# Inverse root in three linked steps, weights scaled by a sum of row maxima, TensorE streaming through the prologue, scan head shared with GpSimd

## The chip, the cores and the metric

The kernel runs on all 8 cores of one Trainium2 chip. Each core works on one image of the batch of eight, and the cores exchange nothing. The metric is the device time in microseconds (us) of the slowest core. A core has five engines: TensorE (PE in the profile; its weight loads are PEld), VectorE (DVE), ScalarE (ACT), GpSimd (POOL) and SyncE (SP), which issues all the transfers here. An engine works through its own list of instructions in order; between engines there are semaphores.

## The reference, cut to what matters

```python
def _L0_conv_ref(X, Wq, bq, Wk, bk, Wv, bv):      # 3x3, dilation 2
    q, k, v = _conv_same(X, Wq, bq), _conv_same(X, Wk, bk), _conv_same(X, Wv, bv)
    attn = jax.nn.softmax(jnp.einsum('bhqf,bhkf->bhqk', q, k), axis=-1)
    return jnp.einsum('bhqk,bhkf->bhqf', attn, v)  # attention within a row of the image

def _L1_conv_ref(inputs, w, b):                    # columns from the last to the first
    def step(h, xcol):
        g = jax.nn.relu(conv_col(xcol + h) + b)    # 5 taps along H
        return (g, g)
    _, gs = jax.lax.scan(step, h0, xs)

def _gn(v, G=32, eps=1e-05):                       # one mean and variance per channel
    return (v - m) / jnp.sqrt(s + eps)

x = x + _L0_conv_ref(_gn(x), ...)                  # x: (8, 64, 128, 32), f32
x = x + _L1_conv_ref(_gn(x), ...)
```

Biases are drawn small and not zero. Each core has one image of 64 rows, 128 columns and 32 channels.

## The kernel before

**First normalisation (prologue).** `xo` holds the image with (row mod 4, channel) on the 128 partitions and comes in five transfers. VectorE takes statistics of each piece as it lands (`stats1`, L720). `last_parts` spreads the last of them over four columns per partition, `gather(0)` on TensorE (L917) adds the partitions of a channel by a matmul with the 0/1 matrix `same`, and `gathered` (L624) combines them into mean and variance, in `gst`. ScalarE takes the square root (`root`, L482), and then loads its table for exp (L488), which takes it 1.28 us. `inverse_root` on VectorE makes 1/sqrt(var + eps) from it: a reciprocal, and one Newton step to mend ScalarE's approximation. Four instructions follow each other there, each waiting for the one before (`link` adds such a wait). Then come the shifts `bi1f` (first group), `bi1` and `bi1l` (last group), and `gn1_ok` lets ScalarE normalise (`normalise`).

**Scaling of the weights.** Products are taken in f16 with a high and a low part for each operand, so the weights are scaled to use the range. `weights_max` (L673, L675) gives the largest absolute weight of each partition, `weights_top` and `weights_diag` with a transpose (L1054) and a matmul with ones (L1057) on TensorE bring the maximum over all partitions to every partition, and `weight_scales` makes the scale. `split_weights` makes `wh` and `wlo` from it, and then VectorE makes the low part `xl` of the normalised input (`lo`, L752).

**TensorE in the prologue.** `keep_warm(count)` issues matmuls of 128x128 by 128x512 whose result is never read (L923), with `xl[3]`, which holds zeros. `WARM = (9, 2, 2, 1, 2)` are the counts at five places; the first is ahead of `gather(0)`.

**Attention.** The image is worked off in 8 groups of 8 rows. Per group: `conv_qk` (nine matmuls, L943: high by high, low weights by high, high weights by low input), `conv_v`, `scores` for the row maxima, `shifted_scores` (L1001 high by high, L1006 with `kl`, L1011 for the shift), exp on ScalarE (L515, L516), `values`, `to_rows`. The keys and the low parts need another half of the partitions: SyncE moves them by transfers within on-chip memory (`move`, L276 to L280). `shifted_scores` waits for all four transfers of low parts (`lo_moved`). The order on each engine is written out by hand in its `step`.

**Second normalisation and scan.** After the last group the statistics are gathered again (`gathered(1)`, `inverse_root(1, sc2[:])`, `bi2`, `gn2_ok`), and then a scan runs over the 128 columns. Step n needs step n-1. The columns are worked in chunks of 16, and the accumulators of a chunk lie in four PSUM banks (q = 0 to 3, column n in bank n mod 4). `fill_high` and `fill_low` put the input's share into a bank (7 matmuls a bank, L1110), `high_step` and `corrections` add the products with the state (L1157). VectorE makes the state's high part in `high_part` (L868) and its low part in `low_part` (L877), alternating. The share of chunk 0 lies ahead of the scan: VectorE makes `xrh`, one half of `xlh`, then `xr32` and `xrl` (L881 to L889), ScalarE one half of `xlh` and both halves of `xl32` (`inputs(0)`, L535), GpSimd `xll` (`split_x(0)`, L409). Afterwards ScalarE makes the inputs of a chunk two chunks ahead, and GpSimd their low parts; chunk 1 is filled in from step 6 on, three matmuls a step.

## Time and profile before

| | before |
|---|---|
| median of 3 runs | 140.97 us (140.73 to 141.10) |
| profiled execution | 141.2 us |
| its span (slowest core, core 1) | 139.4 us |
| spans of the eight cores | 137.7 to 139.4 us |
| PE busy | 119.7 us (86%) |
| DVE busy | 101.5 us (73%) |
| ACT busy | 90.2 us (65%) |
| POOL busy | 35.3 us (25%) |
| chain that ended last | PE 65%, DVE 9%, ACT 8%, DMA 7% |

The span is from the first to the last instruction of a core; the device time holds 1.8 us more. Prologue, attention, second normalisation and scan follow each other: the first product of the convolution starts at 15 us, the scan at 71 us. The busy share is a mean over them.
### The profile page before, as it was taken

Reading aid. Unit: us, or ns where it says so; the run is one execution under the profiler, and the core shown is the slowest. Engines: PE = TensorE matmul, PEld = TensorE weight load, DVE = VectorE, ACT = ScalarE, POOL = GpSimd, SP = SyncE. Lnnn points to the kernel's source line nnn. Section 1 sums busy time; section 2 is a strip of 40 time slices with the busy share of each in tenths; the row PEclk is TensorE's granted clock in tenths of the full one; section 3 lists DMA queues with packets and bytes.
Section 4 is the critical chain, followed back from the end, with each engine's and each line's share of the span. In section 5 each row is a group of like instructions: output and inputs, shape, how many; then the busy total and the mean of one; then the engine's idle time right before and its main releaser. Section 6 shows DMA issues by size and latency. Waiting matters only on the chain.

```text
span 139.4 us, 4526 instructions; the slowest of 8 cores (137.7 to 139.4 us)
## 1 busy us (share of the span) xinstructions
PE 119.7 (86%) x1833; PEld 83.4 (60%) x1833; DVE 101.5 (73%) x407; ACT 90.2 (65%) x166; POOL 35.3 (25%) x67
## 2 busy tenths in 40 slices
PE   4718999799999999984149999999999999999981
PEld 1113254556758767863147868677776868777660
DVE  6767916686998988969676777777777777777762
ACT  4007768799999759674079979795876859442000
POOL 6910424304823113260012031312112221300200
PEclk9999999999999999999555555555555555555555
DMA  4999201111111111100000001010101010010101
GB/s 138 156 298 328 108 0 52 47 56 43 38 35 49 40 51 32 42 0 0 5 0 0 7 0 44 0 39 5 39 5 39 2 36 10 5 39 5 39 0 39
DMA packets 5640, 6.51 MB, mean 47 GB/s; under 512 B 1138, under 2 KB 4084, under 8 KB 5620
## 3 DMA queue, kind: packets, MB, share of 16 engines
q1 hardware_dynamic: 5620, 6.23, 15.4%
q8 instruction: 14, 0.23, 0.8%
q14 instruction: 6, 0.05, 0.1%
HBM read 3.57 MB, written 1.08 MB: 33 GB/s over the span
## 4 chain that ended last, share of the span: by engine, by line
PE 65%; DVE 9%; ACT 8%; DMA 7%; issue 6%; SPq 2%; POOL 1%; ACTq 0%; DVEq 0%; POOLq 0%
PE ps_s L1157 8%; PE ps_t L1157 8%; PE ps_qk L943 7%; DMA xo<-x_rows 5%; PE ps_v L1157 4%; PE ps_o L1157 4%; PE ps_qk L1157 4%; PE ps_x L1157 4%; PE ps_v L911 3%; PE ps_t L1110 2%; ACT ph L516 2%; PE ps_s L1110 2%; PE ps_o L911 2%; DMA kl<-qkl 2%; PE ps_s L923 2%
## 5 line engine op out<-in xcount | busy, mean ns | idle before, releaser
L356 POOL TENSOR_TENSOR qkl<-qk,qq 128x512 f16<-128x512 f32 x8 | 9.3, 1160 | 25.4 <-ACT qk L469 17.4
L563 ACT ACTIVATE res<-xo,wtb 64x128 f32<-64x128 f32 x16 | 8.2, 510 | 5.7 <-POOL og L416 5.5
L799 DVE TENSOR_REDUCE nmax<-ps_s 128x8 bf16<-128x1024 f32 x8 | 9.7, 1215 | 0.8 <-PE ps_s L968 0.7
L535 ACT ACTIVATE xlh<-xo,bi,sc 64x128 f16<-64x128 f32 x15 | 9.1, 606 | 1.6 <-DVE bi L860 1.3
L409 POOL TENSOR_TENSOR xll<-xl,xlh 128x136 f16<-128x136 f32 x8 | 3.5, 441 | 25.5 <-ACT xl L535 25.5
L535 ACT ACTIVATE xl<-xo,bi,sc 64x128 f32<-64x128 f32 x16 | 9.6, 602 | 0.2
L482 ACT ACTIVATE gst<-gst,eps 128x1 f32<-128x1 f32 x2 | 0.6, 296 | 13.6 <-DVE gst L624 13.6
L923 PE MATMUL ps_s<-xl 128*128 128x512 f16 x16 | 7.6, 630 | 2.1 <-DVE xl L647 2.1
L805 DVE TENSOR_TENSOR pl<-pt,ph 128x1024 f16<-128x1024 f32 (+1 forms) x8 | 8.8, 1094 | 0.7 <-ACT ph L516 0.6
L515 ACT ACTIVATE pt<-ps_t,s_scale 128x1024 f32<-128x1024 f32 x7 | 7.9, 1128 | 2.1 <-PE ps_t L1011 2.0
L416 POOL TENSOR_TENSOR og<-og,res 128x264 f32<-128x264 f32 x7 | 5.2, 740 | 13.7 <-ACT og L574 13.6
L468 ACT ACTIVATE kk<-ps_qk,bqk,scales 128x512 f16<-128x512 f32 x7 | 5.5, 786 | 4.8 <-PE ps_qk L943 4.4
L911 PE MATMUL ps_v<-wh,xh 128*128 128x64 f16 x96 | 8.1, 193 | 0.4 <-DVE vl L774 0.4
L752 DVE TENSOR_TENSOR xl<-xn,xh 128x512 f16<-128x512 f32 x8 | 6.3, 793 | 2.6 <-ACT xh L458 2.6
L911 PE MATMUL ps_v<-wh,xl 128*128 128x64 f16 x96 | 8.0, 193 | 0.0
L911 PE MATMUL ps_v<-wlo,xh 128*128 128x64 f16 x96 | 8.0, 193 | 0.0
L516 ACT ACTIVATE ph<-ps_t,s_scale 128x1024 f16<-128x1024 f32 x7 | 7.9, 1126 | 0.0
L404 POOL TENSOR_TENSOR xrl<-xr,xrh 128x128 f16<-128x128 f32 x7 | 2.9, 421 | 17.6 <-ACT xr L535 17.6
L943 PE MATMUL ps_qk<-xh,wh 128*128 128x512 f16 x21 | 6.4, 416 | 0.0
L943 PE MATMUL ps_qk<-xh,wlo 128*128 128x512 f16 x21 | 6.3, 415 | 0.0
L917 PE MATMUL ps_x<-parts,same 128*128 128x60 f32 (+1 forms) x4 | 1.3, 418 | 5.7 <-DVE parts L617 5.7
L911 PEld LDWEIGHTS ps_v<-wh,xh 128*128 128x128 f16 x96 | 5.1, 98 | 1.3 <-DVE vl L774 0.7
(287 smaller groups left out, 433.1 us busy)
## 6 DMA issues: line engine op xcount, KB each, us to landing
raw<-x_taps SPq DMA_DIRECT2D x8, 256.0 KB, 8.3
out<-og SPq DMA_DIRECT2D x8, 132.0 KB, 1.8
xo<-x_rows SPq DMA_DIRECT2D x3, 256.0 KB, 3.0
kk<-kk SPq DMA_DIRECT2D x16, 32.0 KB, 1.9
qq<-qkl SPq DMA_DIRECT2D x16, 32.0 KB, 1.9
kl<-qkl SPq DMA_DIRECT2D x16, 32.0 KB, 1.9
wtb<-w_conv SPq DMA_DIRECT2D x1, 289.0 KB, 7.2
xo<-x_rows SPq DMA_DIRECT2D x2, 128.0 KB, 6.3
```

The source lines that it names most:

```text
L356: nc.gpsimd.tensor_tensor(qkl[s][:], qk[s % 2][:], qq[s][:], ALU.subtract).then_inc(qkl_done, 1)
L515: nc.scalar.activation(pt[s2][:], ps_t[:], ACT.Exp, scale=s_scale[:])
L516: nc.scalar.activation(ph[s2][:], ps_t[:], ACT.Exp, scale=s_scale[:]).then_inc(exp_done, 1)
L535: return nc.scalar.activation(to, columns(frm, chunk, odd), ACT.Identity, bias=bi2[frm, 0:1], scale=sc2[frm, 0:1])
L563: nc.scalar.activation(late[to, :, t0:t0 + COLS], columns(frm, chunk, 1), ACT.Identity, bias=bv[frm])
L752: nc.vector.tensor_tensor(xl[s][:, :, DIL:DIL + W], xn[:, s % 2], xh[s][:, :, DIL:DIL + W], ALU.subtract).then_inc(lo_done, 1)
L799: nc.vector.tensor_reduce(nmax[s][:], ps_s[:], AX_X, ALU.max, negate=True).then_inc(max_done, 1)
L805: nc.vector.tensor_tensor(pl[s][:, halves], pt[s][:, halves], ph[s][:, halves], ALU.subtract).then_inc(pl_done, 1)
L911: last = nc.tensor.matmul(out_ap, lhsT, rhs, start=(n == 0), stop=(n == len(pairs) - 1))
L923: nc.tensor.matmul(ps_s[:, 0].rearrange("p t w -> p (t w)"), xl[3][:, 0, 0:P], xl[3][:, :, 0:W], start=True, stop=True)
L943: last = nc.tensor.matmul(conv_bank(g), w_[:, d, for_qk], x_[s][:, :, DIL * d:DIL * d + W], start=(w_ is wh and x_ is xh and d == 0), stop ...
L1157: mm = nc.tensor.matmul(acc(n), w_[:, d, :], state[:, d:d + width], start=False, stop=last and d == 1, skip_group_check=True)
```

## The change

`inverse_root` goes and `corrected` comes: the reciprocal is taken of the variance (plus eps) by `gathered` while ScalarE takes the root, the factors and shifts are formed for all columns of `base` at once (1 and minus mean, with the masks of the image's edge in `signs`), and after the root three linked instructions remain. The weights' scale comes from the sum over the partitions of their maxima, by one matmul with ones, and no longer from the maximum: `weights_top`, `weights_diag` and the transpose go; `V_SCALE` is changed to suit. `WARM` becomes (25, 4, 5). The wait for the low parts is split, for queries and keys. In the scan's head `xr32` and `xrl` of chunk 0 go from VectorE to GpSimd, `xl32` and `xll` of chunk 0 are made for the odd banks one after the other, by VectorE, ScalarE and GpSimd, and TensorE's first products come in another order.

```diff
-V_SCALE = 2.0 ** -23
+V_SCALE = 2.0 ** -16
...
-WARM = (9, 2, 2, 1, 2)
+WARM = (25, 4, 5)
...
                 for j in range(2):
-                    sp.dma_start(qq[s][k[j]], qkl[s][q[j]]).then_inc(lo_moved[s], 16)
-                    sp.dma_start(kl[s][q[j]], qkl[s][k[j]]).then_inc(lo_moved[s], 16)
+                    sp.dma_start(qq[s][k[j]], qkl[s][q[j]]).then_inc(ql_moved[s], 16)
+                for j in range(2):
+                    sp.dma_start(kl[s][q[j]], qkl[s][k[j]]).then_inc(kl_moved[s], 16)
...
-            split_x(0)
+            def split_first():
+
+                pool.wait_ge(edges_ok, 1)
+                pool.wait_ge(gn2_ok, 1)
+                nc.gpsimd.tensor_scalar(xr32[:, 0], columns(slice(0, P), 0, 1), sc2[:], bi2[:], ALU.mult, ALU.add).then_inc(xr0_full, 1)
+                pool.wait_ge(xr0_full, 1)
+                pool.wait_ge(xr0_high, 1)
+                nc.gpsimd.tensor_tensor(xrl[:, 0, :, 1:COLS + 1], xr32[:, 0], xrh[:, 0, :, 1:COLS + 1], ALU.subtract).then_inc(xr0_split, 1)
+                pool.wait_ge(xl0_high, 2)
+                for q, full in ((1, xl0_near), (3, xl0_full)):
+                    w = slots_of(q)
+                    pool.wait_ge(full, 2)
+                    last = nc.gpsimd.tensor_tensor(xll[:, 0, w], xl32[:, 0, w], xlh[:, 0, w], ALU.subtract)
+                    last.then_inc(xl0_split, 1)
+
+            split_first()
...
-            inputs(0)
+            frm, to, t0 = halves[0]
+            normed_columns(xlh[to, 0, :, t0:t0 + COLS], 0, 0, frm).then_inc(xl0_high, 1)
+            normed_slots(xl32, 1, halves[0]).then_inc(xl0_near, 1)
+            normed_slots(xl32, 3, halves[0]).then_inc(xl0_full, 1)
+            normed_slots(xl32, 3, halves[1]).then_inc(xl0_full, 1)
             inputs(1)
...
+                inverse = gst[:, 4:5]
+                nc.vector.tensor_scalar(gst[:, 2:3], gst[:, 1:2], EPS, None, ALU.add).then_inc(eps_added, 1)
+                if which == 0:
+                    nc.vector.tensor_scalar(base[0][:, 1:4], signs[:], gst[:, 0:1], -0.5 * X_SCALE, ALU.mult, ALU.mult).then_inc(base_ok, 1)
+                else:
+                    nc.vector.tensor_scalar(base[1][:, 1:2], gst[:, 0:1], 0.5, None, ALU.mult).then_inc(base_ok, 1)
+                dve.wait_ge(eps_added, which + 1)
+                nc.vector.reciprocal(inverse, gst[:, 2:3]).then_inc(inverse_ok, 1)
+                if which == 0:
+                    weights_max()
+                dve.wait_ge(base_ok, 3 + which)
+                dve.wait_ge(inverse_ok, which + 1)
+                nc.vector.tensor_scalar(over[which][:], base[which][:], inverse, None, ALU.mult).then_inc(over_ok, 1)
+
+
+            def corrected(which, done):
+
+                root, inverse, square, step = (gst[:, i:i + 1] for i in range(3, 7))
                 dve.wait_ge(std_ok, which + 1)
...
+                link(nc.vector.tensor_scalar(square, root, root, inverse, ALU.mult, ALU.mult))
+                link(nc.vector.tensor_scalar(step, square, 3.0, root, ALU.subtract, ALU.mult))
+                dve.wait_ge(over_ok, which + 1)
+                nc.vector.tensor_scalar(affine[which][:], over[which][:], step, None, ALU.mult).then_inc(done, 1)
...
-            inverse_root(1, sc2[:])
-            nc.vector.tensor_scalar(bi2[:], sc2[:], gst[:, 0:1], -1.0, ALU.mult, ALU.mult).then_inc(gn2_ok, 1)
+            corrected(1, gn2_ok)
...
             high_part(0)
-            nc.vector.tensor_scalar(xr32[:, 0], columns(slice(0, P), 0, 1), sc2[:], bi2[:], ALU.mult, ALU.add).then_inc(xr0_full, 1)
-            dve.wait_ge(xr0_full, 1)
-            nc.vector.tensor_tensor(xrl[:, 0, :, 1:COLS + 1], xr32[:, 0], xrh[:, 0, :, 1:COLS + 1], ALU.subtract).then_inc(xr0_split, 1)
+            w = slots_of(1)
+            nc.vector.tensor_scalar(xl32[to, 0, w, t0:t0 + COLS], columns(frm, 0, 0)[:, w], sc2[frm], bi2[frm], ALU.mult,
+                                    ALU.add).then_inc(xl0_near, 1)
...
-                pe.wait_ge(lo_moved[s], quarter * 64 + 64)
+                pe.wait_ge(ql_moved[s], quarter * 32 + 32)
...
+                pe.wait_ge(kl_moved[s], quarter * 32 + 32)
...
             keep_warm(WARM[1])
-            pe.wait_ge(ident_ok, 1)
             pe.wait_ge(ones_ok, 1)
             pe.wait_ge(wmax_part, 2)
-            nc.tensor.transpose(ps_o[0:2, 0:P], wm[:, 0:2], ident[:]).then_inc(wmax_rows, 1)
+            nc.tensor.matmul(ps_o[:, 0:2], ones[:], wm[:, 0:2], start=True, stop=True).then_inc(wmax_all, 1)
             keep_warm(WARM[2])
-            pe.wait_ge(wmax_diag, 1)
-            nc.tensor.matmul(ps_o[:, P:P + 2], ones[:], diag[:], start=True, stop=True).then_inc(wmax_all, 1)
-            keep_warm(WARM[3])
-            pe.wait_ge(gn1_ok, 1)
-            keep_warm(WARM[4])
             pe.wait_ge(wh_ok, 1)
...
             high_step(1)
+            whole(fill_high(0, 2))
             whole(fill_low(0, 0))
-            whole(fill_high(0, 2))
-            whole(fill_low(0, 2))
             high_step(2)
             whole(fill_high(0, 3))
             whole(fill_low(0, 1))
             corrections(1)
+            high_step(3)
+            whole(fill_low(0, 2))
+            corrections(2)
+            high_step(4)
             whole(fill_low(0, 3))
+            corrections(3)
             passes = iter(())
-            for n in range(3, W):
+            for n in range(5, W):
```

How this stands on the engines. VectorE in the prologue, before, from the combined statistics to the first instruction of the weights' scale:

```order
28 L624 BN_AGGR gst<-ps_x 128x2
29 L626 TENSOR_SCALAR gst<-gst 128x1
30 L673 TENSOR_REDUCE wm<-wtb 128x1
31 L675 TENSOR_REDUCE wm<-wtb 128x1
32 L632 RECIPROCAL gst<-gst 128x1
33 L633 TENSOR_SCALAR gst<-gst 128x1
34 L635 TENSOR_SCALAR gst<-gst 128x1
35 L681 TENSOR_REDUCE w_top<-ps_o 2x1
36 L638 TENSOR_SCALAR sc<-gst 128x1
37 L686 TENSOR_SCALAR diag<-ident,w_top 2x2
38 L714 TENSOR_SCALAR bi1f<-sc,gst,inner 128x1
39 L715 TENSOR_SCALAR bi<-sc,gst 128x1
```

The same place now; `over` and `affine` hold factor and shifts side by side:

```order
30 L638 BN_AGGR gst<-ps_x 128x2
31 L641 TENSOR_SCALAR gst<-gst 128x1
32 L643 TENSOR_SCALAR base<-signs,gst 128x3
33 L647 RECIPROCAL gst<-gst 128x1
34 L694 TENSOR_REDUCE wm<-wtb 128x1
35 L696 TENSOR_REDUCE wm<-wtb 128x1
36 L652 TENSOR_SCALAR over<-base,gst 128x4
37 L659 TENSOR_SCALAR gst<-gst 128x1
38 L660 TENSOR_SCALAR gst<-gst 128x1
39 L662 TENSOR_SCALAR affine<-over,gst 128x4
40 L702 TENSOR_SCALAR wm<-ps_o 128x2
```

Between the combined statistics and the first instruction of the weights' scale (L691, now L702) stood twelve instructions (L716, one more shift, follows the last row shown), one of them waiting for TensorE (L681); there are nine, and none of them waits for TensorE.

TensorE at the head of the scan, before; L1110 is the input's share, L1157 a product with the state:

```order
368 L1157 MATMUL ps_s<-gl_hi,wsh 128x16 x2
369 L1110 MATMUL ps_s<-xrh,wsl 128x68 x2
370 L1110 MATMUL ps_s<-xrl,wsh 128x68 x2
371 L1110 MATMUL ps_t<-cst_x,cst_w 128x68
372 L1110 MATMUL ps_t<-xrh,wsh 128x68 x2
373 L1110 MATMUL ps_t<-xrh,wsl 128x68 x2
374 L1110 MATMUL ps_t<-xrl,wsh 128x68 x2
375 L1157 MATMUL ps_t<-gr_hi,wsh 128x17 x2
376 L1110 MATMUL ps_t<-cst_x,cst_w 128x64
377 L1110 MATMUL ps_t<-xlh,wsh 128x64 x2
378 L1110 MATMUL ps_s<-xlh,wsl 128x64 x2
379 L1110 MATMUL ps_s<-xll,wsh 128x64 x2
```

And now (L1113 and L1160 are the same two helpers):

```order
366 L1160 MATMUL ps_s<-gl_hi,wsh 128x16 x2
367 L1113 MATMUL ps_t<-cst_x,cst_w 128x68
368 L1113 MATMUL ps_t<-xrh,wsh 128x68 x2
369 L1113 MATMUL ps_s<-xrh,wsl 128x68 x2
370 L1113 MATMUL ps_s<-xrl,wsh 128x68 x2
371 L1160 MATMUL ps_t<-gr_hi,wsh 128x17 x2
372 L1113 MATMUL ps_t<-cst_x,cst_w 128x64
373 L1113 MATMUL ps_t<-xlh,wsh 128x64 x2
374 L1113 MATMUL ps_s<-xlh,wsl 128x64 x2
375 L1113 MATMUL ps_s<-xll,wsh 128x64 x2
376 L1160 MATMUL ps_s<-gl_hi,wsl 128x16 x2
377 L1160 MATMUL ps_s<-gl_lo,wsh 128x16 x2
```

Three of bank 2's matmuls (on `ps_t`) moved ahead of the wait for `xrl`, and its other four behind the first correction. From the first matmul with `xrl` to the last of the first correction there were 22 matmuls (370 to 381 before), and there are 15.

VectorE at the head of the scan, before:

```order
137 L884 TENSOR_SCALAR xlh<-xo,sc,bi 64x8x16
138 L868 TENSOR_SCALAR gl_hi<-ps_s 128x17
139 L887 TENSOR_SCALAR xr<-xo,sc,bi 128x128
140 L889 TENSOR_TENSOR xrl<-xr,xrh 128x8x16
141 L868 TENSOR_SCALAR gr_hi<-ps_s 128x16
142 L877 SCALAR_TENSOR_TENSOR gl_lo<-ps_s,gl_hi 128x17
```

And now:

```order
137 L891 TENSOR_SCALAR xlh<-xo,affine 64x8x16
138 L875 TENSOR_SCALAR gl_hi<-ps_s 128x17
139 L895 TENSOR_SCALAR xl<-xo,affine 64x4x16
140 L875 TENSOR_SCALAR gr_hi<-ps_s 128x16
141 L884 SCALAR_TENSOR_TENSOR gl_lo<-ps_s,gl_hi 128x17
```

The two instructions for `xr32` and `xrl` are gone from VectorE and stand on GpSimd; one of half their width has taken their place.

## Rows read from the trace of the kernel before

**Rows 1.** Spans of the cores, with the mean granted clock.
```profile
core 1: 139.4 us, clock 0.736
core 3: 138.5 us, clock 0.724
```

**Rows 2.** The chain that ended last, in order of time: start us, us, what.
```profile
15.08 3.44 PE ps_qk L943 x9
...
23.19 2.67 DMA kl<-qkl
```

**Rows 3.** Timeline of PE, core 1: start us, us, instruction, count, idle before, releaser.
```profile
2.06 4.02 PE L923 MATMUL ps_s<-xl 128*128 128x512 f16 x9 [2.06 <-DVE xl L647]
10.08 0.66 PE L917 MATMUL ps_x<-parts,same 128*128 128x60 f32 x2 [3.99 <-DVE parts L617]
...
11.95 0.37 PE L1054 MATMUL ps_o<-ident,wm 128*2 128x128 f32 x1 [0.37 <-DVE wm L675]
...
17.51 1.00 PE L943 MATMUL ps_qk<-xl,wh 128*128 128x512 f16 x3
...
25.91 0.40 PE L1001 MATMUL ps_t<-qq,kk 64*128 64x128 f16 x8 [0.80 <-DMA kl<-qkl]
```

**Rows 4.** Timeline of PE, core 7.
```profile
2.06 3.41 PE L923 MATMUL ps_s<-xl 128*128 128x512 f16 x9 [2.06 <-DVE xl L647]
```

**Rows 5.** Timeline of PE, core 3.
```profile
8.96 0.65 PE L917 MATMUL ps_x<-parts,same 128*128 128x60 f32 x2 [2.88 <-DVE parts L617]
...
16.14 0.82 PE L943 MATMUL ps_qk<-xl,wh 128*128 128x512 f16 x3 [0.59 <-DVE xl L752]
```

**Rows 6.** Timeline of PE, core 0.
```profile
8.95 0.40 PE L917 MATMUL ps_x<-parts,same 128*128 128x60 f32 x2 [2.87 <-DVE parts L617]
```

**Rows 7.** Timeline of DVE, core 1, prologue.
```profile
10.77 0.43 DVE L624 BATCH_NORM_AGGREGATE gst<-ps_x 128x2 f32<-128x60 f32 x1 [0.84 <-PE ps_x L917]
...
11.30 0.44 DVE L673 TENSOR_REDUCE wm<-wtb 128x1 f32<-128x288 f32 x1
...
13.73 0.16 DVE L691 TENSOR_SCALAR wm<-ps_o 128x2 f32<-128x2 f32 x1 [0.35 <-PE ps_o L1057]
...
14.95 0.62 DVE L741 SCALAR_TENSOR_TENSOR wlo<-wtb,w_scale,wh 128x384 f16<-128x384 f32 x1
...
16.52 1.28 DVE L752 TENSOR_TENSOR xl<-xn,xh 128x512 f16<-128x512 f32 x2
```

**Rows 8.** Timeline of ACT, core 1, prologue.
```profile
11.55 1.28 ACT L488 ACT_TABLE_LOAD   x1
...
13.74 0.59 ACT L446 ACTIVATE xh<-raw,bi,sc 128x256 f16<-128x256 f32 x1
```

**Rows 9.** Timeline of DVE, core 1, from the second normalisation on.
```profile
69.26 0.17 DVE L632 RECIPROCAL gst<-gst 128x1 f32<-128x1 f32 x1 [0.23 <-ACT gst L482]
...
70.53 0.39 DVE L881 TENSOR_SCALAR xrh<-xo,sc,bi 128x128 f16<-128x128 f32 x1
...
71.94 0.30 DVE L889 TENSOR_TENSOR xrl<-xr,xrh 128x128 f16<-128x128 f32 x1
...
73.55 0.18 DVE L877 SCALAR_TENSOR_TENSOR gr_lo<-ps_s,gr_hi 128x16 bf16<-128x16 f32 x1 [0.30 <-PE ps_s L1157]
...
136.02 0.18 DVE L877 SCALAR_TENSOR_TENSOR gl_lo<-ps_o,gl_hi 128x17 bf16<-128x17 f32 x1 [0.32 <-PE ps_o L1157]
```

**Rows 10.** Groups of POOL's instructions: line, shapes, count | busy, mean ns | idle.
```profile
L404 POOL TENSOR_TENSOR xrl<-xr,xrh 128x128 f16<-128x128 f32 x7 | 2.9, 421 | 17.6 <-ACT xr L535 17.6
...
L374 POOL TENSOR_SCALAR wsh<-wb 128x256 f16<-128x256 f32 x1 | 1.3, 1290 | 0.1
```

**Rows 11.** Timeline of ACT, core 1, head of the scan.
```profile
74.62 1.22 ACT L535 ACTIVATE xl<-xo,bi,sc 64x128 f32<-64x128 f32 x2
```

**Rows 12.** Timeline of POOL, core 1, prologue.
```profile
15.06 0.66 POOL L345 TENSOR_SCALAR factor<-factor,scales 128x1 f32<-128x1 f32 x1
```

**Rows 13.** Stretches, core 1: us, PE, PEld, DVE, ACT, POOL busy, PEclk, DMA share, GB/s.
```profile
65.00:70.00 5.00, 1.29 (x5) 0.75 (x5) 3.65 (x16) 0.29 (x1) 0.00 (x0) 0.57 0.02 3
```

More of the change, by code:

```diff
@@ L438, in normalise @@
                 else:
-                    if last is bi1l:
-                        act.wait_ge(bi1l_ok, 1)
                     half = TP // 2
@@ L535, in normed_columns, with normed_slots @@
                 return nc.scalar.activation(to, columns(frm, chunk, odd), ACT.Identity, bias=bi2[frm, 0:1], scale=sc2[frm, 0:1])
+            def normed_slots(dest, q, half):
+                frm, to, t0 = half
+                w = slots_of(q)
+                return nc.scalar.activation(dest[to, 0, w, t0:t0 + COLS], columns(frm, 0, 0)[:, w], ACT.Identity,
+                                            bias=bi2[frm, 0:1], scale=sc2[frm, 0:1])
             def inputs(chunk):
```

105 lines of the change are left out of this document (36 added, 69 removed).

## The prediction

> **What bounds the kernel now.** I read four views in this order. First the cores: spans run from 137.7 to 139.4 us, and the slowest, core 1, sets the time [rows 1]. Next the chain of waits in order of time: it shows what must shrink, and in the prologue it goes through the last piece of `xo`, the gather and the nine matmuls of the first convolution, which take 3.44 us, and then through transfers of `kl` [rows 2]. Then the timelines of core 1, and of others where core 1 can't answer. Last the page: DVE and ACT are each under three quarters busy, PE 86%, so no engine is full over the whole span; the stages must be read one by one.
>
> TensorE runs at half rate in the prologue. Nine matmuls of 512 columns take 4.02 us on core 1 [rows 3]: 512 columns at 1.2 GHz are 0.427 us, nine of them 3.84, and 0.18 is left for the last one's end. Later three take 0.82 [rows 5], which is 3 x 0.213 and the same 0.18: the 2.4 GHz level. At 1.2 GHz three would be 1.46; the three at 17.51 on core 1 take 1.00 [rows 3], so two ran at 2.4 GHz, and the clock rose at about 17.9, after work without a gap since 11.95, for 5.9 us. On core 7 the nine took 3.41 [rows 4]: 0.61 less, so three of them at 2.4 GHz, a rise at about 4.7, after 2.6 us of work. On core 0 the gathering matmul took 0.40 and not 0.66 [rows 3, 6]: there the clock was up when it ran. So a rise comes after 2.6 to 5.9 us of unbroken work, and differs by core.
>
> **The change, part by part.** T stands for the start of the combined statistics on VectorE, 10.77 on core 1 [rows 7].
>
> (a) *25 matmuls ahead of the gather.* They start at 2.06 as the nine do. With a rise at 4.7 six run at 1.2 GHz and nineteen at 2.4: the end is at 8.7. With a rise at 2.06 + 5.9 = 8.0 fourteen run at 1.2: 8.0 + 11.1 x 0.213 = 10.4. The gather could run at 10.08 on core 1, but at 8.96 on core 3 [rows 3, 5], and stands behind the stream in the same queue. For core 1 I take an end at 10.3: 0.2 late. For core 3 it is some 1.2 us late. In return the gather runs at the high clock: 0.40 for 0.66, a gain of 0.26 [rows 3, 6]. So T stays near 10.75 on core 1, and core 3 loses 1.0.
>
> (b) *Root and weights' scale.* The first instruction of the scale starts at 13.73 = T + 2.96 [rows 7]. Now: the small instruction ahead of the row maxima costs 11.30 - 11.20 = 0.10; two more of its kind with one wait put them at T + 0.73. From their start to TensorE's answering instruction it is 11.95 - 11.30 = 0.65 [rows 3, 7], so the matmul with ones starts at T + 1.38. It is not in the trace: the nearest are the transpose at 0.37 and the gather at 0.66 [rows 3]; I take 0.4 (two columns). VectorE in that time does `over`, then three linked instructions at (70.53 - 69.26)/5 = 0.25 each [rows 9]: T + 1.9. So the scale starts 1.05 us earlier, between 0.8 and 1.2 by the two prices. The instructions behind it are the same ones, down to the low part of the first group at 16.52 = T + 5.75 [rows 7].
>
> ScalarE doesn't gain that much: the first group's high part is done at 13.74 + 0.59 = 14.33 = T + 3.56, and ScalarE's table load, which ends at 11.55 + 1.28 = 12.83 = T + 2.06 with one small instruction behind it [rows 8], lets it move by under 0.2. So the first convolution starts at T + 3.4. That is covered: six matmuls at 2.4 GHz take 1.3 us, to T + 4.7, and the last three wait for VectorE's low part. On core 3, where the clock rose earlier, those three already start at 16.14 with an idle stretch put down to `xl` [rows 5], at T + 6.50 (its T is 8.96 + 0.65 + 0.03 = 9.64). Less 1.05 that is T + 5.45; with 0.82 for the three, the convolution ends at T + 6.27. Core 1 ended it at 15.08 + 3.44 = 18.52 = T + 7.75 [rows 2]. With T at 10.73: 17.0, **1.5 us earlier on core 1**. The clock gives about 0.7 of it, 1.0 of the work falling away gives the rest. Core 3 gets 1.05 - 1.0, next to nothing.
>
> From there ScalarE, GpSimd, the moves and TensorE each start on what the convolution releases, so the shift is handed on. What could eat a part is TensorE's own work in attention, the largest share of the chain, but it begins with the same convolution.
>
> (c) *Split wait for the low parts.* The eight matmuls at 25.91 wait 0.80 us for the last of four transfers, which chains at 23.19 + 2.67 [rows 2, 3]. Their own operands are now the first two transfers and land ahead of the last, so they can fit into the gap of 0.80; the gain is at most their own length, 0.40, of which 0.07 is the last one's end: **0.33 us** (0 if the last landing slips). On core 1 this is the only wait of TensorE for a transfer that I count; the later groups I take at nothing.
>
> (d) *Second root.* Five steps from 69.26 to 70.53 [rows 9], at 0.25 each, become three, less up to 0.15 for `over`, which stands in front of them: **0.33 us** (0.2 to 0.5).
>
> (e) *Head of the scan.* Let G be 70.53, the start of `xrh` [rows 9]. Now `xrl` is done at 71.94 + 0.30 = G + 1.71 and the low part of step 1 starts at 73.55 = G + 3.02; from there to that of step 126 at 136.02 it is 62.47/125 = 0.500 us a step [rows 9], and I let the rest of the scan keep that. GpSimd has to make both tensors. Its 128x128 subtraction takes 0.42 [rows 10]. The scaling of 128x128 is not in the trace: the nearest is 1.29 for 128x256 with 0.2 to 0.3 of it fixed, so 0.75; the ends are 0.42 and 1.29. With two hand-overs of 0.1 `xrl` is there at G + 1.3 (1.0 to 1.9). Then 15 matmuls and no longer 22 stand up to the end of the first correction: seven fewer at 68 columns and 1.2 GHz, 0.057 each, are 0.4. VectorE loses two instructions and gains half of one. Together the earliest would be some 0.8; but the four matmuls of each bank that were put off now stand between the next steps, and take about 0.3 back. I take **0.4 us** (-0.3 to 0.8). ScalarE does four small instructions where it did three, so chunk 1's last input stays at 74.62 + 1.22 = 75.84 = G + 5.3 [rows 11]; it is wanted in step 8, behind the low part of step 7 at 73.55 + 6 x 0.5 = 76.55. The lead of 0.7 covers a gain of 0.4, but not the whole 0.8.
>
> *A rule against (e).* Under "Who interferes with whom" the Trainium skill (SBUF — State Buffer) says that VectorE and GpSimd share one pair of ports, and that an instruction of either can block the other's for its whole length, VectorE's scaling of tensors among them. The trace agrees in one place: GpSimd's instruction for one element took 0.66 us, from 15.06 to 15.72 [rows 12], and VectorE's two-operand instruction on the weights ran from 14.95 to 15.57 [rows 7]. What it would do here is the first rival.
>
> *Sum* for core 1: 1.5 + 0.33 + 0.33 + 0.4 = 2.6, from 139.4 to 136.8. For core 3: 0.05 + 1.06 from 138.5 [rows 1]: 137.4. In another execution the late rises and late landings fall on other cores, and the slowest of eight lies near the worse of these two: 137.2, which is 2.2 below the span. From 141.2 of the profiled execution that gives 139.0; the median of the runs lies 0.23 below that execution, so **138.8 us**. Its own range is 137.6 to 139.5. 0.3% is 0.4 us, about what this kernel's runs can tell from no change.
>
> **The rivals.**
>
> *GpSimd and VectorE block each other in the scan's head.* For it: the 0.66 us instruction; GpSimd's scaling, up to 1.29 long, is let go by the same `gn2_ok` as VectorE's three. Against: in (e) each needs the other only once. Price: `xlh` or `xl32` on VectorE waits up to 0.75 for GpSimd, the 0.4 is lost and 0.3 more: 139.5. 20%.
>
> *The clock falls again in the gaps of the new prologue.* For it: the clock fell in the stretch from 65 to 70 us, where PE was busy 1.29 of 5.00 [rows 13]. Against: between gather and convolution nine more matmuls stand, about 2 us of work in some 3.4. Price: six matmuls at 1.2 GHz, and up to three more, where VectorE is waited for anyway: 0.5 to 1.1 more. 139.7. 10%.
>
> *Slower: the clock doesn't rise under the stream.* Place: the gather behind 25 matmuls at 1.2 GHz, at 2.06 + 25 x 0.427 = 12.74, which is 2.66 late on core 1. For it: on core 1 nine matmuls did not raise it. With the low clock (b) leaves the convolution's end at 13.43 + 7.75 - 1.05 = 20.1, 1.6 after now; less 1.06 from (c) to (e): 141.6 by the median's scale. With that clock (b) to (e) bring 1.05 + 1.06 = 2.1, so it decides from a stream end of about 12.2 on. Against: core 7 and core 0. 6%.
>
> *The gain is not handed on*: it ends in attention, where TensorE has its own work, or on a core that has none. Only (d) and a part of (e) remain: 140.7. 6%.
>
> **How the numbers follow.** 58% for the forecast, 20, 10, 6 and 6 for the rivals. Faster by over 0.3%: 58 + 20 + 9, and one of the last: 0.88; within: 0.06; slower: 0.06. The range takes in both first rivals and stops short of the last two: 137.7 to 140.2.
>
> **What would show it.** In the changed kernel's profile: the 25 matmuls end between 8.7 and 10.4, the gather takes about 0.40, `affine` ends at about T + 2.0, the scale starts at T + 1.9, the first convolution's three last matmuls follow `xl` at T + 5.45; the matmuls with `qq` start before those with `kl` have their data; three links after the root; `xrl` by G + 1.3. I am wrong if the stream ends after 11, if the first six matmuls of the convolution take 0.427 each, or if VectorE's `xlh` starts more than 0.1 behind `xrh`'s end.

## The result, and the profile after

The changed kernel takes **139.02 us** (median of 4 runs, 138.76 to 139.35), the kernel before 141.03 beside it: a ratio of 0.9864, 95% interval 0.9838 to 0.9889. It is faster by 1.4%. Forecast were 138.8 us and a range of 137.7 to 140.2. The profiled execution of the changed kernel took 139.35 us. Some executions of any kernel run at a lower clock on one die and take some per cent longer; the ratios and mean spans in this text are of the others.

The spans of the first four cores, with the clock (before: [rows 1]):

```profile
core 0: 136.9 us, clock 0.726
core 1: 136.0 us, clock 0.727
core 2: 137.5 us, clock 0.724
core 3: 136.4 us, clock 0.726
```

Core 1, the slowest before, is now among the first; the other four lie at 136.0 to 136.3, and core 2 alone sets the time. The prologue on TensorE, core 3: start us, us, instruction, count, idle before it and its releaser (before: [rows 5]).

```profile
2.06 7.97 PE L930 MATMUL ps_s<-xl 128*128 128x512 f16 x25 [2.06 <-DVE xl L666]
9.87 0.33 PE L924 MATMUL ps_x<-parts,same 128*128 128x60 f32 x2
...
11.61 0.35 PE L1062 MATMUL ps_o<-wm,ones 128*128 128x2 f32 x2 [0.55 <-DVE wm L696]
...
13.64 0.81 PE L950 MATMUL ps_qk<-xh,wh 128*128 128x512 f16 x3 [0.58 <-ACT xh L454]
14.29 0.81 PE L950 MATMUL ps_qk<-xh,wlo 128*128 128x512 f16 x3
15.72 0.82 PE L950 MATMUL ps_qk<-xl,wh 128*128 128x512 f16 x3 [0.63 <-DVE xl L759]
16.38 0.25 PE L918 MATMUL ps_v<-wh,xh 128*128 128x64 f16 x3
...
23.08 0.40 PE L1009 MATMUL ps_t<-qq,kk 64*128 64x128 f16 x8
23.83 0.40 PE L1015 MATMUL ps_t<-qq,kl 32*128 32x128 f16 x8 [0.35 <-DMA kl<-qkl]
```

The stream ends at 10.03, the gather takes 0.33, and every three matmuls of the convolution take 0.81 or 0.82: the 2.4 GHz level throughout the convolution, on all cores. The convolution waits for its operands twice. VectorE of the same core, and ScalarE's second root (before, on core 1: [rows 7, 9]):

```profile
10.23 0.43 DVE L638 BATCH_NORM_AGGREGATE gst<-ps_x 128x2 f32<-128x60 f32 x1 [1.18 <-PE ps_x L924]
12.06 0.23 DVE L662 TENSOR_SCALAR affine<-over,gst 128x4 f32<-128x4 f32 x1
12.20 0.15 DVE L702 TENSOR_SCALAR wm<-ps_o 128x2 f32<-128x2 f32 x1
...
66.20 0.32 DVE L638 BATCH_NORM_AGGREGATE gst<-ps_x 128x2 f32<-128x36 f32 x1 [0.80 <-PE ps_x L924]
66.62 0.30 ACT L490 ACTIVATE gst<-gst,eps 128x1 f32<-128x1 f32 x1 [4.70 <-DVE gst L638]
66.75 0.17 DVE L647 RECIPROCAL gst<-gst 128x1 f32<-128x1 f32 x1
67.02 0.23 DVE L652 TENSOR_SCALAR over<-base,gst 128x2 f32<-128x2 f32 x1
67.16 0.27 DVE L659 TENSOR_SCALAR gst<-gst 128x1 f32<-128x1 f32 x1
67.71 0.23 DVE L662 TENSOR_SCALAR affine<-over,gst 128x2 f32<-128x2 f32 x1
68.04 0.39 DVE L888 TENSOR_SCALAR xrh<-xo,affine 128x128 f16<-128x128 f32 x1
68.47 0.43 DVE L891 TENSOR_SCALAR xlh<-xo,affine 64x128 f16<-64x128 f32 x1
...
70.30 0.18 DVE L884 SCALAR_TENSOR_TENSOR gr_lo<-ps_s,gr_hi 128x16 bf16<-128x16 f32 x1 [0.30 <-PE ps_s L1160]
```

With T = 10.23 the scale starts at T + 1.97. In the head of the scan `xlh` starts right behind `xrh` and `gr_lo`, the low part of step 1, at G + 2.26 (before: G + 3.02). GpSimd in the head, core 3, and TensorE at step 8, core 2:

```profile
68.15 0.63 POOL L417 TENSOR_SCALAR xr<-xo,affine 128x128 f32<-128x128 f32 x1 [9.19 <-DVE affine L662]
68.86 0.42 POOL L420 TENSOR_TENSOR xrl<-xr,xrh 128x128 f16<-128x128 f32 x1
...
74.78 0.24 PE L1113 MATMUL ps_v<-xlh,wsh 128*128 128x64 f16 x1 [0.20 <-ACT xl L543]
```

The same points on two cores, in us. The row "convolution's end" is the first value matmul behind it.

| | core 1 before, after | core 3 before, after |
|---|---|---|
| T | 10.77, 10.37 | 9.64, 10.23 |
| convolution's end | 18.35, 16.51 | 16.80, 16.38 |
| first matmuls with `kl` | 26.24, 24.11 | 25.02, 23.83 |
| second combined statistics | 68.52, 66.47 | 67.60, 66.20 |
| `xrh` (G) | 70.53, 68.32 | 69.60, 68.04 |
| low part of step 1 | 73.55, 70.57 | 72.61, 70.30 |
| low part of step 8 | 77.02, 74.28 | 76.09, 74.03 |
| first `og` of the last chunk | 136.11, 132.74 | 135.18, 133.10 |

Read down core 3: 0.42 from the convolution, 0.77 from there to `kl`, 0.21 in attention, 0.16 in the root, 0.75 in the head, of which 0.25 is given back by step 8. On core 2 the last group of attention tells why it is the last core:

```profile
58.14 0.39 PE L999 MATMUL ps_t<-qq,kl 32*128 32x128 f16 x4 [0.79 <-DMA kl<-qkl]
...
DMA to landing us min/median/max: 1.8/1.9/3.9
```

The second line is for all sixteen transfers of `kl` on core 2: one of them took 3.9 us where the median is 1.9. On core 3 the longest took 2.7 and the last group waits for none.

### The profile page after: what moved, and what is told of

It is laid out like the page before. It is cut to its first block, busy times and chain, and to the rows that moved or that the text cites. A ratio compares the mean times of both kernels' runs of the same rounds, so it can differ in the third digit from the quotient of the medians.

```text
span 137.5 us, 4569 instructions; the slowest of 8 cores (136.0 to 137.5 us)
## 1 busy us (share of the span) xinstructions
PE 119.2 (87%) x1850; PEld 84.2 (61%) x1850; DVE 99.6 (72%) x406; ACT 89.8 (65%) x167; POOL 36.6 (27%) x70
## 4 chain that ended last, share of the span: by engine, by line
PE 60%; DVE 12%; ACT 10%; issue 6%; DMA 4%; SPq 3%; POOL 2%; ACTq 0%; POOLq 0%; DVEq 0%
PE ps_t L1160 7%; PE ps_s L1160 7%; PE ps_s L930 6%; PE ps_qk L950 5%; PE ps_v L1160 4%; PE ps_o L1160 4%; DMA kl<-qkl 4%; PE ps_qk L1160 4%; PE ps_x L1160 3%; PE ps_v L918 2%; PE ps_s L1113 2%; PE ps_t L1113 2%; PE ps_o L918 2%; POOL qkl L354 2%; ACT ph L524 2%
## 5 line engine op out<-in xcount | busy, mean ns | idle before, releaser
L930 PE MATMUL ps_s<-xl 128*128 128x512 f16 x34 | 10.2, 463 | 2.1 <-DVE xl L666 2.1
L543 ACT ACTIVATE xlh<-xo,affine 64x128 f16<-64x128 f32 x15 | 9.1, 606 | 1.4 <-DVE affine L662 1.1
L543 ACT ACTIVATE xl<-xo,affine 64x128 f32<-64x128 f32 x14 | 8.4, 600 | 0.2
L930 PEld LDWEIGHTS ps_s<-xl 128*128 128x128 f16 x34 | 3.9, 120 | 7.1 <-issue 3.2
L950 PE MATMUL ps_qk<-xl,wh 128*128 128x512 f16 x21 | 5.7, 379 | 0.6 <-DVE xl L759 0.6
L950 PE MATMUL ps_qk<-xh,wh 128*128 128x512 f16 x21 | 5.7, 380 | 0.6 <-ACT xh L454 0.6
L918 PE MATMUL ps_o<-vh,ph 128*128 128x33 f16 x64 | 5.8, 180 | 0.0
```

Of the source, the lines that this page charges most:

```text
L543: return nc.scalar.activation(to, columns(frm, chunk, odd), ACT.Identity, bias=bi2[frm, 0:1], scale=sc2[frm, 0:1])
L918: last = nc.tensor.matmul(out_ap, lhsT, rhs, start=(n == 0), stop=(n == len(pairs) - 1))
L930: nc.tensor.matmul(ps_s[:, 0].rearrange("p t w -> p (t w)"), xl[3][:, 0, 0:P], xl[3][:, :, 0:W], start=True, stop=True)
L950: last = nc.tensor.matmul(conv_bank(g), w_[:, d, for_qk], x_[s][:, :, DIL * d:DIL * d + W], start=(w_ is wh and x_ is xh and d == 0), stop ...
```

## The experiments

Each ran in five rounds beside the kernel before, in four sets, each set on a chip of its own; the changed kernel was run once more with the second set, and not with the third and fourth. Effects under 0.5 us are read from the positions in the traces; the medians carry noise of about that size, since one late core makes them. The mean of the eight cores' spans, over the executions of a kernel, is steadier and is given beside the time as "mean span": 138.3 to 138.6 us for the kernel before in all four sets, 136.5 for the changed kernel in both of its runs. It says what an edit does to the cores; the time says what it does to the slowest.

### The stream alone, and the change without it

```diff
-WARM = (9, 2, 2, 1, 2)
+WARM = (25, 2, 2, 1, 2)
```

> The kernel before with 25 matmuls ahead of the gather instead of 9, and nothing else of the change. Theory: the stream alone brings little, since after it the first convolution still waits for the low part. The clock rises once at 6 to 8 us and stays; the gather takes 0.33 and starts at 9.6 to 10.2; the scale starts at T + 2.96, the last three matmuls at T + 6.5, the convolution ends at T + 7.2, so at 17.1 to 17.9 on all cores where it was 16.8 to 18.35. The slowest core gains 0.3 to 0.6 us: 140.4 to 140.8, against 141.0 before. Rival: the high clock is most of the change, and this kernel comes out at 139.6 or less. Second rival: the stream makes seven cores of eight later and nothing better, 141.2 or more.

Measured: 141.23 us, ratio 0.9985 (0.9955 to 1.0016), mean span 137.9. The time shows no gain, though the cores end 0.6 us earlier in the mean. The convolution did end earlier, at 16.1 to 17.35 us. Core 0, VectorE's first combined statistics and the start of the scale, and TensorE's last three matmuls of the convolution:

```profile
9.69 0.43 DVE L624 BATCH_NORM_AGGREGATE gst<-ps_x 128x2 f32<-128x60 f32 x1 [0.87 <-PE ps_x L917]
12.21 0.16 DVE L691 TENSOR_SCALAR wm<-ps_o 128x2 f32<-128x2 f32 x1
...
15.74 0.82 PE L943 MATMUL ps_qk<-xl,wh 128*128 128x512 f16 x3 [0.81 <-DVE xl L752]
```

The scale starts at T + 2.52, where it was T + 2.96 before, with not one instruction of VectorE less: the transpose and the matmul with the diagonal are faster at the high clock (0.27 for 0.37 and 0.38 for 0.58 on core 0). On core 2, whose clock fell behind the stream, it is T + 2.91. And six of the eight cores now wait 0.2 to 1.15 us for `kl` in the last group, where before none did. That was not expected.

```diff
-WARM = (25, 4, 5)
+WARM = (9, 4, 5)
```

> The changed kernel with 9 matmuls ahead of the gather instead of 25, the rest as it is. Theory: the gather starts with the data, at 8.9 to 10.1, at 0.40 or 0.66 by the clock; the clock falls or never rises on some cores before the convolution, which there takes 4.0 us and ends at T + 7.4 in place of T + 6.15. The core with the late piece and the low clock ends it at 18.1 and sets the time: 139.6 to 140.4, against 139.0 for the changed kernel. Rival: the wait behind the stream costs as much as its clock gives, since T is up to 0.7 earlier on seven cores: 138.8 to 139.2, no difference.

Measured: 139.40 us, ratio 0.985 (0.9806 to 0.9894), which can't be told from the changed kernel's 0.9864 or 0.9835; mean span 136.5, the same. TensorE of core 4, and two stretches of that core (us, busy of PE, PEld, DVE, ACT, POOL, clock, DMA share, GB/s):

```profile
9.87 0.65 PE L924 MATMUL ps_x<-parts,same 128*128 128x60 f32 x2 [4.11 <-DVE parts L631]
...
14.44 1.36 PE L950 MATMUL ps_qk<-xh,wh 128*128 128x512 f16 x3
...
9.00:10.00 1.00, 0.13 (x1) 0.16 (x1) 0.69 (x3) 0.00 (x0) 0.00 (x0) 0.50 1.08 318
10.00:12.00 2.00, 2.00 (x6) 0.87 (x7) 1.41 (x8) 0.96 (x2) 0.00 (x0) 0.50 1.00 312
```

The granted clock is 0.50 from 9 to 15 us, behind 4.1 us without work. Yet the scale starts at T + 1.97 here too: the new chain of weights loses nothing by the low clock, since VectorE's own links are the longer side. On seven cores the last three matmuls still wait for `xl` or follow at T + 5.5, and the convolution ends at T + 6.15 as in the changed kernel; on core 4 it is T + 6.4. The time lies between the theory's 139.6 and the rival's 139.2; the mean span speaks for the rival: with the new chain, the wait behind the stream costs what its clock gives.

### The old head, and the joined wait

The first kernel takes back all of (e) on GpSimd, ScalarE, VectorE and TensorE:

```diff
-                nc.gpsimd.tensor_scalar(xr32[:, 0], columns(slice(0, P), 0, 1), sc2[:], bi2[:], ALU.mult, ALU.add).then_inc(xr0_full, 1)
...
+            nc.vector.tensor_scalar(xr32[:, 0], columns(slice(0, P), 0, 1), sc2[:], bi2[:], ALU.mult, ALU.add).then_inc(xr0_full, 1)
...
-            for n in range(5, W):
+            for n in range(3, W):
```

> The changed kernel with the old head of the scan (VectorE makes xr32 and xrl, ScalarE all of xl32 for the first chunk, the old order of the matmuls). Theory: from xrh to the low part of step 1 it is 3.0 us again in place of 2.26, and step 8 has no wait (0.50 in place of 0.70 to 0.74 from the low part of step 7), so the head gives 0.53 net and this kernel takes 139.5 to 139.6. Rival: the cores' spread and the later scan hide a part, 139.0 to 139.3.

Measured: 139.89 us, 0.9899 (0.9855 to 0.9942), mean span 137.2. `xrh` and the low part of step 1 on VectorE, core 0:

```profile
68.61 0.39 DVE L870 TENSOR_SCALAR xrh<-xo,affine 128x128 f16<-128x128 f32 x1
...
71.62 0.18 DVE L866 SCALAR_TENSOR_TENSOR gr_lo<-ps_s,gr_hi 128x16 bf16<-128x16 f32 x1 [0.30 <-PE ps_s L1142]
```

3.01 us again, and step 8 takes 0.49: the head is worth 0.5 us. The median says 0.9, but two of its cores also waited 1.1 and 1.2 us for the last group's `kl`.

```diff
+                pe.wait_ge(kl_moved[s], quarter * 32 + 32)   # behind the wait for ql_moved
...
-                        pe.wait_ge(kl_moved[s], quarter * 32 + 32)
...
-                pe.wait_ge(kl_moved[s], quarter * 32 + 32)
```

> The changed kernel with TensorE waiting for all four transfers of the low parts ahead of the matmuls with qq, as before. Theory: in the first group the matmuls with kl start where they do now plus 0.33, the length of the eight matmuls that again stand behind the last landing; later groups do not move; 139.2 to 139.4. Rival: the two landings of kl are later than those of qq by under 0.1 on the slowest core, nothing is lost, 139.0. The wait of 0.79 us that core 2 showed for kl in the last group belongs to a single late landing: in this kernel it is another core's or nobody's.

Measured: 140.59 us, 0.9933 (0.9899 to 0.9967), mean span 137.6, over 1 us more than either theory said. In the first group it is as expected: from the convolution's end to the matmuls with `kl` 7.9 us in the mean of the cores, and 7.6 in the changed kernel. The rest is in the last group, where all eight cores wait 0.3 to 1.4 us. Core 0:

```profile
58.74 0.38 PE L995 MATMUL ps_t<-qq,kk 64*128 64x128 f16 x4 [1.23 <-DMA kl<-qkl]
```

So in three kernels some transfers landed a microsecond late, in one group or another, by something that no edit named. This was the open question.

### What makes a transfer late

The issues of the first group's transfers by the sync engine, core 3, changed kernel; under them from the same core's DMA view the queue row of 20 to 22 us:

```profile
19.43 1.12 SPq L276 DMA_DIRECT2D qq<-qkl  x2
20.59 1.89 SPq L278 DMA_DIRECT2D kl<-qkl  x2
22.53 1.19 SPq L273 DMA_DIRECT2D kk<-kk  x2
...
q8 instruction: 1, 0.02, 3.2%
```

The pair of `kl` takes 1.89 and not 1.2 (1.76 to 2.44 on the eight cores), and beside it runs one packet of another queue, `instruction`: 16 KB of program code. The whole kernel has 14 of them (0.23 MB; six of 8 KB in a further queue are left aside), 6 to 9 us apart in attention, each 0.9 to 1.7 us long; between two lie some 260 matmuls and weight loads, so they are taken to be TensorE's program. Before, the first of them ran at 21.9 to 23.4 us and met the landing of the last `kl`: that is the 2.67 us in the chain [rows 2]. The last group of core 2, two stretches of the DMA view, 55.4 to 56.9 and 56.9 to 57.6 us:

```profile
q1 hardware_dynamic: 45, 0.03, 7.5%
q8 instruction: 1, 0.02, 6.5%
...
q1 hardware_dynamic: 3, 0.00, 2.5%
```

Three packets of the moves come only after the code packet is through, and TensorE waits for them. On core 3 the same stretch behind the code packet holds none: there they were served first. The Trainium skill (DMA: Bandwidth & Descriptors, "Queues, rings and completion order") says that a DMA engine takes turns between its queues packet by packet, and that one row of queues is the runtime's own, for refills among others; these rows agree as far as they show packets of the moves on both sides of a code packet that stands in a queue apart. The Trainium skill (Advanced Engine Details and Errata, "ISA Cache") also gives cached code in pieces of 16 KB, which are 256 instructions; 0.23 MB in 14 packets, some 260 instructions apart, agrees.

The test shifts TensorE's program and nothing else: the same columns in more matmuls.

```diff
-            keep_warm(WARM[0])
+            keep_warm(13)
+            keep_warm(24, TP // 2)   # 256 columns each
```

> The changed kernel with its stream of 25 matmuls of 512 columns written as 13 of 512 and 24 of 256: the same columns, twelve matmuls (24 instructions with their weight loads) more in TensorE's program, nothing else. Theory: each piece of TensorE's program is brought by one 16 KB transfer of the instruction queue that takes 0.9 to 1.5 us and delays the moves that run beside it; in the changed kernel the first of these after the prologue starts at 20.5 to 21 us, beside the first group's kl. With the program shifted it starts before 18.5, ahead of the moves of the low parts, so no issue of kl or qq takes longer than 0.6 in the first group, TensorE doesn't wait for kl, and from the convolution's end to the matmuls with kl it is 7.0 to 7.1 us in place of 7.3 to 8.0: 138.3 to 138.6, a ratio 0.3 to 0.5% below the changed kernel's. Rival: the stall is the transfer queue's own, every 12 issues, and the instruction queue only coincides: the same stall at kl, 139.0.

Measured: 138.50 us, 0.9827 (0.9794 to 0.9861), mean span 135.8. Core 3, as above; the code packet now stands in 16 to 18 us and none in 18 to 22. Below, TensorE:

```profile
18.68 1.12 SPq L276 DMA_DIRECT2D qq<-qkl  x2
19.84 1.19 SPq L278 DMA_DIRECT2D kl<-qkl  x2
...
22.65 0.40 PE L1015 MATMUL ps_t<-qq,kl 32*128 32x128 f16 x8
```

No idle time ahead of `kl`, and from the convolution's end to these matmuls it is 7.01 to 7.02 us on every core, where the changed kernel had 7.3 to 8.0. The changed kernel did not run on this chip. Against the kernel before, its ratios of 0.9864 and 0.9835 put the gain in time at 0.1 to 0.5 us, with intervals that overlap; the mean span is 0.7 below, and the positions don't overlap. The rival, a stall of the transfer queue's own, has fallen. In the traces some 195 of TensorE's instructions, weight loads counted, have started when the first packet does, in the changed kernel (195 on every core) and here (193 to 199); twelve more matmuls with their weight loads ahead of it bring the packet from 4.1 to 4.2 us behind the convolution's end to 1.2 to 1.8.

### The second set: what the change left

> The changed kernel itself on the chip of this call, as the bar for the three beside it. Both theories: a ratio of 0.984 to 0.989 to the kernel before. The theory of a stalling transfer queue adds: one transfer's issue or landing near 22.6 us takes 0.5 to 1.3 us longer than the others, on every core, and TensorE again waits 0.2 to 0.7 us for kl in the first group.

Measured: 139.03 us, 0.9835 (0.9775 to 0.9895), mean span 136.5, with waits of 0.4 to 0.7 us for the first `kl` on seven cores.

`kl` behind the negated maxima, in every group:

```diff
+                pe.wait_ge(max_done, g + 1)
+                ...
+                        nc.tensor.matmul(ps_t[:, j, tp, :], nmax[s % 2][:, j, tp:tp + 1].to_broadcast([P, P]), identb[:],
+                                         start=False, stop=False, skip_group_check=True)
                 pe.wait_ge(kl_moved[s], quarter * 32 + 32)
```

> The changed kernel with the eight matmuls of the negated maxima put between those with kk and those with kl, in every group. Theory: the wait for kl of 0.2 to 0.7 us in the first group and the 0.79 of core 2 in the last are covered by work that has its data, 0.3 to 0.5 us: from the convolution's end to the exponentials of the first group it is 0.3 to 0.5 shorter, 138.5 to 138.8 where the changed kernel has 139.0, a ratio 0.2 to 0.35% lower. Rival: the landing of kl, not TensorE, sets the exponentials, the gain in the first group is given back while TensorE is full in attention, 139.0.

Measured: 139.45 us, 0.9851 (0.9784 to 0.9919), mean span 136.7: nothing gained. The first group no longer waits for `kl`, but from the first exponentials to those of the seventh group it is 30.0 to 30.4 us where the changed kernel takes 29.8: the gain is given back in attention, and three cores wait 0.6 to 1.0 in the last group. The rival holds.

```diff
-                nc.vector.tensor_scalar(over[which][:], base[which][:], inverse, None, ALU.mult).then_inc(over_ok, 1)
...
-                link(nc.vector.tensor_scalar(square, root, root, inverse, ALU.mult, ALU.mult))
+                nc.vector.tensor_scalar(square, root, root, inverse, ALU.mult, ALU.mult).then_inc(square_ok, 1)
+                nc.vector.tensor_scalar(over[which][:], base[which][:], inverse, None, ALU.mult).then_inc(over_ok, 1)
+                dve.wait_ge(square_ok, which + 1)
```

> The changed kernel with over computed between the first and the second linked instruction behind the root, where VectorE waits for its own result. Theory: over and its wait stood between the root and the first linked instruction, so from the second combined statistics to xrh it is 1.65 to 1.70 us in place of 1.84, the same 0.1 to 0.2 in the prologue from T to the scale; together 0.2 to 0.35 us, 138.7 to 138.8. Rival: the link grows by what over takes, since VectorE runs in order: 1.84 again, 139.0.

Measured: **137.99 us**, 0.9748 (0.9693 to 0.9802), 1.04 below the changed kernel in the same set; mean span 135.5. VectorE, core 0, and the issues of `kl` there:

```profile
66.61 0.32 DVE L638 BATCH_NORM_AGGREGATE gst<-ps_x 128x2 f32<-128x36 f32 x1 [0.80 <-PE ps_x L925]
67.42 0.27 DVE L658 TENSOR_SCALAR gst<-gst 128x1 f32<-128x1 f32 x1
67.61 0.22 DVE L659 TENSOR_SCALAR over<-base,gst 128x2 f32<-128x2 f32 x1
68.31 0.39 DVE L889 TENSOR_SCALAR xrh<-xo,affine 128x128 f16<-128x128 f32 x1
...
20.35 1.22 SPq L278 DMA_DIRECT2D kl<-qkl  x2
```

1.70 us from the statistics to `xrh`, and T + 1.83 for the scale: 0.14 and 0.13 as said. Most of the rest is the first group, 7.02 us from the convolution's end to `kl` on all cores (7.6 in the mean in the changed kernel of this set), since the first code packet starts at 17.0 to 18.0 and not at 19.8 to 21.15. TensorE's instructions are the same in both kernels, yet only 171 to 173 of them have started at the packet, where it was 195; why isn't settled. So most of this gain is luck of place, and not the edit's own.

```diff
-FILL_FROM = 6
+FILL_FROM = 7
```

> The changed kernel with the fill of the next chunk begun one step later (step 7 of 16, not 6). Theory: TensorE's wait of 0.2 us for ScalarE's xlh in step 8 disappears, from the low part of step 7 to that of step 8 it is 0.50 in place of 0.70 to 0.74, and the scan ends 0.22 earlier: 138.8. Rival: the wait moves to step 9 or the last fill matmul to step 16, where it stands in front of that step: no gain or a loss, 139.0 to 139.4.

Measured: 139.48 us, 0.984 (0.9779 to 0.9901), mean span 136.3. The low parts of steps 7 and 8, VectorE, core 3:

```profile
73.60 0.18 DVE L884 SCALAR_TENSOR_TENSOR gr_lo<-ps_t,gr_hi 128x16 bf16<-128x16 f32 x1
74.09 0.18 DVE L884 SCALAR_TENSOR_TENSOR gl_lo<-ps_s,gl_hi 128x17 bf16<-128x17 f32 x1
```

0.49, and no later step gives it back; the mean span is lower by the 0.2 of the theory. The median doesn't show it: in the profiled execution core 2 waited 1.5 us for the last group's `kl` and ended at 138.2, the other seven at 135.1 to 136.9.

### Put together

Both edits; then both with 50 matmuls of 256 columns ahead of the gather; then with 42.

> The changed kernel with over between the two links and the fill of the next chunk begun at step 7. Theory: the two edits add up, 1.70 us from the second combined statistics to xrh, 1.83 from T to the scale, 0.50 from the low part of step 7 to that of step 8; the first code transfer falls at 17 to 18 us as with over alone: 137.7 to 137.9, a ratio of 0.972 to 0.976. Rival: the cores whose last group's kl meets a code transfer at 54 to 56 us set the time in both kernels, and the 0.2 of the fill is not seen in it, 138.0.

> As the kernel before this, with the stream written as 50 matmuls of 256 columns: 50 instructions more in TensorE's program. Theory: the code transfer that falls at 53 to 55 us beside the last group's kl comes some 1.2 us earlier and meets kl on fewer cores or none; the spread of the cores' second combined statistics shrinks from 2.0 to under 1.3 us: 137.2 to 137.6. Rival: one of the other transfers, at 28 or 35 us, now meets a move that counts, 138 or more.

> As the kernel before this with 42 matmuls of 256 columns ahead of the gather and no longer 50: the columns of 21 full matmuls, 16 instructions fewer in TensorE's program. Theory: the combined statistics' operands are ready at 8.8 to 9.5 us and the gather waits behind the stream until 9.1 to 10.4; a stream that ends 0.85 earlier (4 x 0.213) lets the gather start at 8.9 to 9.8, at the high clock still, and the first convolution ends at 15.2 to 16.1 where it was 15.5 to 16.8: 137.3 to 137.7, a ratio of 0.974 to 0.977. Rival: the last piece of the input or the late core sets the time and not the stream, 137.9 to 138.1; or the clock falls again behind the shorter stream, with six matmuls of the convolution at 0.427, 138.1 to 138.6.

Measured: 138.05 us, 0.9797 (0.9761 to 0.9832), mean span 135.6; 137.99 us, 0.9786 (0.9752 to 0.982), mean span 135.5; 137.92 us, 0.9755 (0.9709 to 0.9802), mean span 134.9. All three lie below the kernel before and, by the mean span, about 0.9 to 1.6 below the changed kernel. The first two are no better than `over` late alone (0.9748, mean span 135.5), so the fill shows no gain on top of it, and in time each lies at its rival's number and not at its theory's (the third's ratio alone is within its theory's range). In the second the cores' statistics lie within 1.03 us (65.10 to 66.13), in the first within 1.14, so the theory's shrinking from 2.0 was not the work of the shifted code; the second's spans lie within 0.6. In the third the convolution ends at 15.4 to 16.0 and seven cores at 134.0 to 135.4, as the theory said, but core 2 ends at 137.1. Its `kl` in the last group, and its output transfer:

```profile
56.99 0.39 PE L1000 MATMUL ps_t<-qq,kl 32*128 32x128 f16 x4 [0.74 <-DMA kl<-qkl]
...
out<-og SPq DMA_DIRECT2D x1, 132.0 KB, 3.3
```

On core 1 that output takes 2.0, and a code packet runs beside both. Core 6 waits 0.8 for its last `kl` too and ends at 135.1, so most of core 2's lateness is the output. That a code packet delays an output is argued from this one case: the other seven have a packet beside theirs too and take 1.8 to 2.0, as outputs without one do. The table gathers what the code packets did: the start of the first and of the sixth over the eight cores, and TensorE's waits for `kl` that the trace puts down to the transfer.

| kernel | first packet | wait, first group | sixth packet | wait, last group |
|---|---|---|---|---|
| before | 21.9 to 23.4 | 0.7 to 1.2 | 57.1 to 58.4 | none |
| changed | 20.3 to 20.8 | 0.2 to 0.7 | 54.7 to 55.6 | core 2: 0.8, core 5: 0.15 |
| stream on before | 17.9 to 19.0, core 2 21.6 | three cores to 0.8 | 54.4 to 56.8 | six cores, 0.2 to 1.15 |
| joined wait | 20.0 to 21.3 | all | 55.1 to 56.4 | all, 0.3 to 1.4 |
| over late | 17.0 to 18.0 | none | 53.3 to 55.3 | five, 0.2 to 1.2 |
| code shifted | 16.8 to 18.3 | none | 53.6 to 55.2 | core 0: 0.3 |
| both, 50 matmuls | 15.8 to 17.3 | none | 52.8 to 54.5 | two, 0.2 and 0.5 |

For the first group the place counts from the convolution's end on the same core. Where the packet starts up to 1.8 us behind it, no core waits for `kl`; where it starts 2.0 behind, as on two cores of the stream's kernel, they wait 0.3; in the changed kernel it starts 4.05 to 4.2 behind and costs 0.2 to 0.7, and the one core without a wait, in its second run, has it 4.4 behind.

For the last group the traces of all fourteen runs, 112 cores, show the same thing more sharply. On 87 cores the sixth packet starts up to 1.45 us behind the issue of the last `kl`; there the transfer lands 2.6 to 4.6 us behind its issue, where it is 1.8 to 1.9 undisturbed, and always 1.05 to 1.7 behind the packet's end. On the other 25 the packet starts 1.5 to 2.3 behind the issue, as on all eight cores of the kernel before; 19 of the transfers land at 1.8 to 1.9 and six at 3.5 to 4.3, again 1.05 to 1.2 behind the packet's end. TensorE waits where that landing is later than its own work.

## Why the prediction was right, and where it was not

The time, 139.02 for 138.8, is within its range; but terms that were too small and a loss that it did not have stood against each other. By its own steps:

- **(a) The stream.** Forecast an end at 8.7 to 10.4; it ends at 9.54 to 10.4. The gather takes 0.33 on seven cores and 0.40 on one (forecast 0.40). Core 3 lost 0.6 of T, not 1.0. That the stream itself is worth nothing beside the new chain (mean span 136.5 with 25 matmuls and with 9), and beside the old one 0.6 in the mean and nothing in the time, was not said.
- **(b) Root and scale.** T + 1.96 for T + 1.9, T + 5.49 for T + 5.45, the end at T + 6.31 for T + 6.27 (the tables' point, the first value matmul, is T + 6.15). Core 1 gained 1.84, forecast 1.5. The sizes held, the reason given for them did not: the step put 1.0 us to work falling away. With the old chain at the high clock it is T + 2.52, so the work is worth 0.56 and 0.44 was TensorE's low clock in the transposes.
- **(c) The split wait.** Forecast 0.33; joining it again costs 0.3 in the first group. But "0 if the last landing slips" was the only word on landings, and "the later groups I take at nothing" is the step that failed: the first group gained 0.77 on core 3, of it 0.3 by the split and the rest because a code packet delayed the last landing less than before, and core 2 lost 0.8 in the last group by another.
- **(d) The second root.** Forecast 0.33, 0.2 at the least; it is 0.16. Five steps did become three, but these take 0.88 on core 3 (67.16 to 68.04) and not 0.75, and the first of them starts 0.24 behind the end of ScalarE's root (66.92), where it was 0.04 before and up to 0.15 was allowed for `over`. With `over` in the gap of the links the term becomes 0.30, 2.00 less 1.70.
- **(e) The head.** Forecast 0.4 net; it is 0.50: `xrl` is done at G + 1.24 for G + 1.3, 0.75 gained at step 1, 0.25 given back at step 8. The lead of 0.7 there was named, and that it doesn't cover 0.8.
- **Sum.** Core 1 was to end at 136.8 and ended at 136.0; core 3 at 137.4 and ended at 136.4. Neither surplus is the sum's merit: on core 1 it is 0.34 in the convolution and 0.63 in the scan, whose step was 0.500 before and 0.495 after, less 0.17 in (d); on core 3 it is 0.37, 0.44 and 0.21 in convolution, first group and attention, 0.10 in the head, less 0.17. The slowest, forecast at 137.2, is core 2 with 137.5, by its late `kl`. Without that wait core 0 with 136.9 would have been the slowest, 0.3 under the forecast.

The rivals. *Blocked ports*: `xlh` starts 0.43 behind the start of `xrh`, 0.04 behind its end, while GpSimd's 0.63 us instruction runs from 68.15 to 68.78, and no instruction of either waits; the rule of the Trainium skill (SBUF — State Buffer, "Who interferes with whom") on shared ports costs nothing here that can be seen. *The clock falls in the new prologue*: not on any core of the changed kernel; with the short stream it does, for nearly no price. *The clock doesn't rise*: not seen. *The gain is not handed on*: it was, almost whole.
